# New work orders at the start and at the end of a fused attention and feed-forward kernel, with four staging buffers for raw weights in place of two

**Profile.** The page is one execution under the profiler, slowest core; times in us unless marked ns, Lnnn a source line. Parts: engine busy times, 40 slices in busy tenths (PEclk is TensorE's granted clock), DMA queues, the critical chain, the costliest instruction groups (busy, mean ns, idle before and its releaser), DMA issues.

```text
span 2811.6 us, 39966 instructions
## 1 busy us (share of the span) xinstructions
PE 2592.2 (92%) x14521; PEld 2009.7 (71%) x14536; DVE 1698.8 (60%) x2848; ACT 1195.0 (43%) x1878; POOL 694.7 (25%) x764
## 2 busy tenths in 40 slices
PE   3778889999999999999999999999999999999996
PEld 3556676777777677777777777776777777777764
DVE  4455555576666665656665666666656566656653
ACT  2444444444444444443444444444444534444431
POOL 1344442221222122222222221221222222222220
PEclk8889899999999999999999999999999999999998
DMA  4654554445443554534444454435544344444531
GB/s 132 192 186 152 168 195 144 145 133 172 156 152 110 164 182 128 163 110 160 161 151 141 133 167 158 150 113 170 175 140 151 121 159 161 144 141 131 165 98 45
DMA packets 264554, 416.17 MB, mean 148 GB/s; under 512 B 102058, under 2 KB 126634, under 8 KB 264362
## 3 DMA queue, kind: packets, MB, share of 16 engines
q1 hardware_dynamic: 264362, 413.63, 46.1%
HBM read 360.86 MB, written 52.69 MB: 147 GB/s over the span
## 4 chain that ended last, share of the span: by engine, by line
PE 83%; DVE 5%; ACT 4%; issue 3%; DMA 2%; POOL 1%; SPq 1%; DVEq 0%; ACTq 0%; POOLq 0%
PE ring L964 29%; PE pj_a L964 24%; PE pj_b L964 12%; PE ring L1178 4%; PE m L1168 2%; PE cen_q L1157 2%; PE var L1136 2%; PE cen_k L1157 1%; PE cen_k L1158 1%; PE cen_q L1158 1%; PE ring L1005 1%; ACT L886 1%; PE var L1147 1%; DVE r_parts L721 1%; PE ring L1084 1%
## 5 line engine op out<-in xcount | busy, mean ns | idle before, releaser
L700 DVE SCALAR_TENSOR_TENSOR y_q<-pj_a,conv,y_q 128x504 f32<-128x504 f32 (+2 forms) x384 | 281.7, 734 | 404.6 <-ACT y_q L881 395.5
L443 POOL TENSOR_TENSOR og_lo<-gt,og_hi 128x512 fp32r<-128x512 f32 x128 | 165.2, 1291 | 859.9 <-ACT og_hi L911 859.9
L964 PE MATMUL pj_a<-ht_hi,wg 128*128 128x512 f32 x1024 | 356.3, 409 | 2.0 <-DVE y_q L700 2.0
L964 PE MATMUL pj_a<-ht_hi,wq 128*128 128x512 f32 x1024 | 348.6, 402 | 2.8 <-DVE ht_lo L556 1.5
L964 PE MATMUL pj_b<-ht_hi,wk 128*128 128x512 f32 x1024 | 336.5, 389 | 8.4 <-DVE c_k L729 8.4
L964 PE MATMUL ring<-wo,og_hi 128*128 128x512 f32 x1024 | 321.0, 395 | 8.1 <-DMA wo<-parts_o 4.3
L964 PE MATMUL ring<-wv,ht_hi 128*128 128x512 f32 x1024 | 321.9, 395 | 0.0
L700 DVE SCALAR_TENSOR_TENSOR y_k<-pj_b,conv,y_k 128x504 f32<-128x504 f32 (+2 forms) x384 | 281.9, 734 | 63.5 <-ACT y_k L881 54.4
L869 ACT ACTIVATE sq_q<-cen_q 128x512 f32<-128x512 f32 x128 | 76.5, 598 | 441.9 <-PE cen_q L1158 441.9
L964 PEld LDWEIGHTS pj_a<-ht_hi,wq 128*128 128x128 f32 x1024 | 200.4, 196 | 48.8 <-issue 3.3
L964 PEld LDWEIGHTS ring<-wo,og_hi 128*128 128x128 f32 x1024 | 190.4, 189 | 62.2 <-issue 13.4
(11 more groups left out here) (206 smaller groups left out, 5136.7 us busy)
## 6 DMA issues: line engine op xcount, KB each, us to landing
wq<-parts_q SPq DMA_DIRECT2D x112, 512.0 KB, 3.7
wk<-parts_k SPq DMA_DIRECT2D x112, 512.0 KB, 4.4
wg<-parts_g SPq DMA_DIRECT2D x112, 512.0 KB, 3.5
wv<-parts_v SPq DMA_DIRECT2D x112, 512.0 KB, 6.3
wo<-parts_o SPq DMA_DIRECT2D x112, 512.0 KB, 5.6
keep<-keep_rows SPq DMA_DIRECT2D x256, 64.0 KB, 3.6
wo<-parts_w SPq DMA_DIRECT2D x32, 512.0 KB, 5.5
acc<-in_x_dram SPq DMA_DIRECT2D x8, 1024.0 KB, 6.7
```

Of the source, the lines that this page charges most:

```text
L443: G.tensor_tensor(og_lo[:, u % OG_RING, :], gt[:, u % GT_RING, :], og_hi[:, u % OG_RING, :].bitcast(F32), ALU.subtract).then_inc(S["oglo"], 1)
L700: V.scalar_tensor_tensor(out=yy[:, :, k:], in0=pp[:, :, :L - k], scalar=conv[:, i, h, 3 - k:4 - k], in1=yy[:, :, k:], op0=ALU.mult, op1=AL ...
L964: last = T.matmul(psum, a, b, start=start and n == 0 and m == 0, stop=stop and n == len(pairs) - 1 and m == 2)
```

**Old kernel.**

| | before |
|---|---|
| median of 3 runs | 2813.45 us (2812.87 to 2815.73) |
| the profiled execution | 2813.33 us, span 2811.6 us |
| TensorE (PE) busy | 2592.2 us, 92% of the span |
| VectorE (DVE), ScalarE (ACT), GpSimd (POOL) busy | 60%, 43%, 25% |
| granted TensorE clock, mean | 0.965 |
| chain that ended last | PE 83%, DVE 5%, ACT 4%, issue 3%, DMA 2% |

**Computes.**

```python
xc = einsum('bct,bcd->bdt', x, cond_w[subjects])
q, k = (layernorm(silu(causal_dwconv(xc @ W, taps))) for each head)   # W is Wq, Wk
v, gate, beta = xc @ Wv, silu(xc @ Wg), sigmoid(xc @ Wb + bb)
for t in range(64):
    S = (1 - beta[t]) * S + beta[t] * outer(v[t], k[t]);  o[t] = S @ q[t]
x = x + (o * gate) @ Wo
h = x @ W2.T + ((x @ A[adapter].T) @ B[adapter].T) * scaling[adapter]
gamma = mean(abs(ffn_w), axis=-1);  tern = clip(round(ffn_w / (gamma + eps)), -1, 1)
hn = h / rms(h);  s = max(abs(hn)) / 127
x = x + (clip(round(hn / (s + eps)), -127, 127) @ tern.T) * gamma * s + ffn_b
```

**Change tried.** The table of tiles is ordered anew for every group, with the turning tiles x2 and xqt and the ternary product f placed between v and o tiles. The setup of W2, A, B and the ternary weights becomes tiles of the slots 0 to 6 (FIRST_TILES). The raw weights get four buffers (the two new ones are hb, which the feed-forward part uses later), and a split block is saved three blocks later. The last group has tables of its own (LAST_TILES, END_TILES), takes W2 into the buffer of the value weights, and four slots are left after the last head where there were eleven. The diff, cut:

```diff
-    5: ([("x2", -1, None, 0), ("v", 0, 1, 0), ("x2", -1, None, 1)], [("xa", -1, None, 0), ("v", 0, 1, 1)]),
...
-    10: ([("f", -1, None, 2), ("v", 0, 2, 0)], [("f", -1, None, 3), ("v", 0, 2, 1)]),
-    11: ([("v", 0, 2, 2)], [("v", 0, 2, 3)]),
...
+    5: ([("v", 0, 1, 0), ("x2", -1, None, 0)], [("v", 0, 1, 1), ("x2", -1, None, 1)]),
+    6: ([("v", 0, 1, 2), ("xa", -1, None, 0)], [("h", -1, None, 0), ("x2", -1, None, 2)]),
+    7: ([("h", -1, None, 1), ("x2", -1, None, 3), ("v", 0, 1, 3)],
+        [("small", -1, None, 0), ("xa", -1, None, 1), ("quant", -1, None, 0), ("quant", -1, None, 1)]),
+    8: ([("h", -1, None, 2), ("h", -1, None, 3), ("xqt", -1, None, 0)], [("xqt", -1, None, 1), ("small", -1, None, 1)]),
+    9: ([("o", 0, 0, 0), ("f", -1, None, 0), ("quant", -1, None, 2), ("quant", -1, None, 3), ("o", 0, 0, 1)],
+        [("o", 0, 0, 2), ("f", -1, None, 1), ("o", 0, 0, 3)]),
+    10: ([("v", 0, 2, 0), ("xqt", -1, None, 2)], [("v", 0, 2, 1), ("xqt", -1, None, 3)]),
+    11: ([("v", 0, 2, 2), ("f", -1, None, 2)], [("v", 0, 2, 3), ("f", -1, None, 3)]),
...
-NO_BANK = ("small", "quant")
+
+FIRST_TILES = {
+    0: ([], [("ad", 0, None, 0)]),
+    1: ([("sa", 0, None, 0)], [("sb", 0, None, 0)]),
+    2: ([], [("sw", 0, None, 0)]),
+    3: ([], [("sw", 0, None, 1), ("gam", 0, None, 0)]),
+    4: ([("sw", 0, None, 2)], [("sw", 0, None, 3)]),
+    5: ([("st", 0, None, 0)], [("st", 0, None, 1)]),
+    6: ([("st", 0, None, 2)], [("st", 0, None, 3)]),
+}
+
+LAST_TILES = {
+    13: ([("o", 0, 1, 2)], [("o", 0, 1, 3), ("v", 0, 3, 0)]),
+    14: ([("v", 0, 3, 1)], [("v", 0, 3, 2), ("v", 0, 3, 3)]),
+    15: ([], [("o", 0, 2, 0), ("o", 0, 2, 1), ("o", 0, 2, 2)]),
+}
+END_TILES = {
+    0: ([("o", -1, 2, 3)], []),
+    3: ([("o", -1, 3, 0), ("o", -1, 3, 1), ("x2", -1, None, 0), ("o", -1, 3, 2), ("x2", -1, None, 1), ("o", -1, 3, 3)],
+        [("xa", -1, None, 0), ("h", -1, None, 0), ("x2", -1, None, 2), ("h", -1, None, 1), ("x2", -1, None, 3),
+         ("small", -1, None, 0), ("xa", -1, None, 1), ("quant", -1, None, 0), ("quant", -1, None, 1), ("h", -1, None, 2),
+         ("xqt", -1, None, 0), ("h", -1, None, 3), ("f", -1, None, 0), ("xqt", -1, None, 1), ("small", -1, None, 1),
+         ("f", -1, None, 1), ("quant", -1, None, 2), ("quant", -1, None, 3), ("xqt", -1, None, 2), ("f", -1, None, 2),
+         ("xqt", -1, None, 3), ("f", -1, None, 3)]),
+}
+NO_BANK = ("small", "quant", "ad", "gam")
...
-RAW_SLOTS = 2
+RAW_SLOTS = 4
+SAVE_LAG = 3
...
-    SLOTS = UNITS + 11
+    SLOTS = UNITS + 4
...
-        raw = rows_b
         tern = sb("tern", [P, KC, D], BF16)
...
+        raw = [rows_b[:, 0, :], rows_b[:, 1, :], hb[:, 0, :], hb[:, 1, :]]
+        beta_row = xq[0:H].rearrange("p a d -> p (a d)").bitcast(F32)
+        keep_row_ = xqt[0:H].rearrange("p a d -> p (a d)").bitcast(F32)
...
-        w2_src = v
...
+        w2_src, ffn_src = acc[:, 1], v[:, 1]
+        a_src, b_src, ad_src = v[:, 0, 2, :], v[:, 0, 3, :], decay
...
+        sums_out = tern[:, 0:2, :].rearrange("p k d -> p (k d)").bitcast(F32)
...
+
+            saved = [0]
+
+            def save_splits(end):
+
+                while saved[0] < end:
+                    sp.wait_ge(S["w_split"], saved[0] + 1)
+                    save(*split_order[saved[0]])
+                    saved[0] += 1
 
             def load_raw(block_):
                 name, n = block_
                 no = split_no[block_]
                 if no >= RAW_SLOTS:
                     sp.wait_ge(S["w_split"], no - RAW_SLOTS + 1)
-                    save(*split_order[no - RAW_SLOTS])
                 sp.dma_start(raw_slot(name, no), block_src(name, n)).then_inc(S[f"raw_in{no % RAW_SLOTS}"], 16)
+                save_splits(no - SAVE_LAG + 1)
 
             def load_x(g):
-                if g > 1:
+                if g == 1:
+                    sp.wait_ge(*made("sw", 0, KC - 1))
+                elif g > 1:
                     sp.wait_ge(S["out_done"], 16 * HT * (g - 1))
                 sp.dma_start(acc[:, g % 2], x_rows[g].rearrange("i p d -> p i d")).then_inc(S["x_in"], 16)
...
+            def load_last_w2(part):
+                if part == 0:
+                    sp.wait_ge(*made("v", GROUPS * SETS - 1, HT - 1))
+                sp.dma_start(block_both("v", part), parts_w2[part]).then_inc(S["wv_in"], 16)
...
-            for b in split_order[:RAW_SLOTS]:
-                load_raw(b)
             sp.dma_start(subj_row[:], subjects.rearrange("(o b) -> o b", o=1)).then_inc(S["subj_in"], 16)
             load_x(0)
-            sp.dma_start(w2_src[:, 1], ffn_w.rearrange("(t p) d -> p t d", p=P)).then_inc(S["dense_in"], 16)
-            sp.dma_start(w2_src[:, 0], W2.rearrange("(t p) d -> p t d", p=P)).then_inc(S["dense_in"], 16)
+            load_raw(split_order[0])
+            load_raw(split_order[1])
             sp.wait_ge(S["subj_in"], 16)
             sp.wait_ge(S["setup_pool"], 2)
             load_cond(0)
-            sp.dma_start(a_src, A2.rearrange("n r d -> (n r) d")).then_inc(S["setup_in"], 16)
...
+            for i, (cw, cb) in enumerate(((qconv_w, qconv_b), (kconv_w, kconv_b))):
+                sp.dma_start(conv[:, i, :, 0:4], cw.rearrange("(h p) t -> p h t", p=P)).then_inc(S["tab_in"], 16)
+                sp.dma_start(conv[:, i, :, 4:5], cb.rearrange("(h p o) -> p h o", p=P, o=1)).then_inc(S["tab_in"], 16)
             sp.dma_start(wb_raw, Wb.rearrange("(k p) h -> p k h", p=P)).then_inc(S["wb_in"], 16)
-            for i, (cw, cb) in enumerate(((qconv_w, qconv_b), (kconv_w, kconv_b))):
-                sp.dma_start(conv[:, i, :, 0:4], cw.rearrange("(h p) t -> p h t", p=P)).then_inc(S["setup_in"], 16)
-                sp.dma_start(conv[:, i, :, 4:5], cb.rearrange("(h p o) -> p h o", p=P, o=1)).then_inc(S["setup_in"], 16)
+            load_raw(split_order[2])
             for n, w, b in (("q", qn_w, qn_b), ("k", kn_w, kn_b)):
...
+            sp.dma_start(bb_col[:], bb.rearrange("(p o) -> p o", o=1)).then_inc(S["tab_in"], 16)
+
+            def save_out(g, t):
+                sp.wait_ge(*taken("f", g, t))
+                sp.dma_start(out_rows[g, t], acc[:, g % 2, t, :]).then_inc(S["out_done"], 16)
+
+            def load_late():
+                sp.dma_start(ad_src[:, 0:B].bitcast(I32), adapters.rearrange("(o b) -> o b", o=1).broadcast_to([P, B])
+                             ).then_inc(S["late_in"], 16)
+                sp.dma_start(ad_src[:, 64:65], scalings.rearrange("(n o u) -> n o u", o=1, u=1).broadcast_to([NAD, RANK, 1])
+                             ).then_inc(S["late_in"], 16)
+                sp.dma_start(a_src, A2.rearrange("n r d -> (n r) d")).then_inc(S["late_in"], 16)
+                for t in range(KC):
+                    sp.dma_start(b_src[:, t * P:(t + 1) * P].rearrange("p (n r) -> p n r", n=NAD),
+                                 B2[:, t * P:(t + 1) * P, :].rearrange("n o r -> o n r")).then_inc(S["late_in"], 16)
...
-                if h == 2 and g >= 1 and g * SETS - 1 >= SETS:
+                if h == (1 if g == GROUPS else 2) and g > 1:
                     for part in range(SET):
                         load_o(g * SETS - 1, part)
...
+                if U == UNITS - 1:
+                    for part in range(SET):
+                        load_last_w2(part)
...
+                    if U == 0:
+                        load_late()
+                    elif U == 1:
+                        sp.dma_start(w2_src, W2.rearrange("(t p) d -> p t d", p=P)).then_inc(S["dense_in"], 16)
+                    elif U == 2:
+                        sp.wait_ge(S["dense_in"], 16)
+                        sp.dma_start(ffn_src, ffn_w.rearrange("(t p) d -> p t d", p=P)).then_inc(S["dense_in"], 16)
+                    elif U == 5:
+                        sp.wait_ge(*taken("sw", 0, KC - 1))
+                        for k in range(KC):
+                            sp.dma_start(parts_w2[k], block_both("o", k)).then_inc(S["w2_out"], 16)
+                        sp.wait_ge(S["late_dve"], LATE_GAMMA)
+                        sp.dma_start(gamma_row.rearrange("(t p) -> p t", p=P), st[:, 1, :]).then_inc(S["gamma_out"], 16)
+                    if U in (H - 1, H + 2):
+                        save_splits(split_no[blocks[-1]] + 1)
                 if H <= U + 1 < UNITS:
...
+                if h in (10, 12) and 1 <= g < GROUPS:
+                    for t in range(h - 10, h - 8):
+                        save_out(g - 1, t)
                 if h == 12 and g + 1 < GROUPS:
...
+            for t in range(HT):
+                save_out(GROUPS - 1, t)
...
-            dve.wait_ge(S["setup_in"], 16 * SETUP_LOADS)
+            dve.wait_ge(S["tab_in"], 16 * TAB_LOADS)
             for n in "qk":
                 step(V.tensor_scalar(ln[n][:, 2:3], ln[n][:, 0:1], -0.5, None, ALU.mult))
-            hot = st[:, 2:4, :].rearrange("p a b -> p (a b)")
...
-            for k in range(KC):
-                dve.wait_ge(S["setup_pe"], k + 1)
...
+            def adapter_scales():
```

(181 more changed lines are left out.)

64 lines of the change are left out of this document (11 added, 53 removed), and 8 rows, old and new, of tables (SLOT_TILES, SPLIT_PARTS).

**Estimate beforehand.** The prediction took TensorE to bound the kernel in the middle, 1885 of 1950 us busy. From 2813 us it took 25 for the start, 32 for slots 0 to 18 and 20 for the end: about 2736 us, range 2700 to 2775.

**Outcome.** Change in run time: -4.5%.

The kernel after takes 2688.68 us (median of 4 runs, 2688.02 to 2689.84) against 2813.92 us before: a ratio of 0.9552, 95% interval 0.9540 to 0.9564, or 125 us less. The prediction was 2736 us with a range of 2700 to 2775; the direction was right and the size was not.

A forecast was written before the change was run, and what follows sets the result against it.

The forecast's parts named there:

- The start: Before the first projection: without the feed-forward loads ahead, projections from about 28 us, not after 50; net gain about 25 us.
- The slots in which the weights are split: Slots 0 to 18: four raw-load buffers in place of two give back part of TensorE's idle and slow-clock time, 32 us.
- the bound: Slots 0 to 18, over 350 us: about 75 us, from the same work at the middle's time per TensorE instruction.
- The middle: Stretch where TensorE is busy 1885 of 1950 us at clock 0.99: the change can win little there.
- The end: After the last head: W2 into the other buffer, o tiles ahead and x2 interleaved with o give about 20 us.
- The sum: Whole kernel: 2813 - 25 - 32 - 20, about 2736 us.
- The way to the other side: First slots paced by VectorE, ScalarE, GpSimd; setup delays them; table stalls 112 later slots half a us; about 2830 us; chance 0.03.

**Why the prediction was right in direction and too small.**

The main cause of the measured outcome is that the raw weight blocks are loaded earlier, into four buffers and ahead of the saves. With two buffers and the old order of saves put back (each split block stored ahead of the next raw load in the queue), and all else of the change kept, the kernel took 2762.44 us and not 2688.68: 73.8 of the 125.2 us. Of these, two buffers with only the order of the saves kept (2737.76 us) leave 49.1 us to the buffers and 24.7 us to the order. The second is the new order of the small tiles (2734.01 us with the old table, 45.3 us), the third the start (2716.08 us with the setup ahead of the first slot, 27.4 us). The new order at the end of the last group brought nothing by the traces (97.7 us before, 97.5 after). The single undoings add up to 73.8 + 45.3 + 27.4 = 146.5 us, 21 us more than the whole change, so the parts are not independent. One overlap is likely: with two buffers, the slots 1 to 18 took 411.5 us with the setup in them and 399.8 us in the kernel before, without it but with the old table; with four buffers the setup in them cost nothing measurable (343.0 us with it, 348.2 us without). Two buffers together with the setup first and the new table was not run, so how the 21 us divide stays open.

**The start: right.** The prediction had projections at about 28 us instead of 55, and a net gain of 25 us. They start at 29.66 us after and at 57.75 us before, the gate of head 0 ends 29.6 us sooner, and undoing the move alone cost 27.4 us. What TensorE waits for in the first 50 us is now the conditioning weights, 14.6 us, where it was the last of the setup loads, 30.8 us.

**The slots in which the weights are split: the mechanism was right, the term was mis-sized.** The prediction said that raw loads through two buffers hold ScalarE up and with it the order of all engines, set the bound at about 75 us, and took "less than half, 32 us", with no row or reason for the share. The traces show 56.8 us less in the slots 1 to 18 (399.8 to 343.0 us), three quarters of the bound, and undoing the buffers and the order of the saves alone costs 68.5 us there. ScalarE's waits for raw blocks are 103.3 us with two buffers and the old order of saves, and 15.9 us with four, all else alike. They count because every engine works through its slots in a fixed order. The trace of the kernel before shows one such chain whole at the end of slot 0, from ScalarE's split over its silu, GpSimd and VectorE to TensorE (start us, length us, instruction, and in square brackets how long the engine had waited and for what):

```profile
73.56 0.63 ACT L794 ACTIVATE wv<-rows_b 128x512 fp32r<-128x512 f32 x1 [4.29 <-DMA rows_b<-in_L_attn_Wv_dram]
75.50 0.63 ACT L886 ACTIVATE y_k<-y_k 128x512 f32<-128x512 f32 x1
76.22 0.62 POOL L439 TENSOR_SCALAR s_hi_k<-y_k 128x512 fp32r<-128x512 f32 x1 [0.69 <-ACT y_k L886]
76.87 1.74 DVE L707 TENSOR_TENSOR s_lo_k<-y_k,s_hi_k 128x512 fp32r<-128x512 f32 x1 [7.14 <-POOL s_hi_k L439]
78.67 0.80 PE L1157 MATMUL cen_k<-s_hi_k,center 128*128 128x512 f32 x1 [8.61 <-DVE s_lo_k L707]
```

TensorE lost twice, once by standing (65.4 us idle before, 24.9 after) and once by its clock (0.88 before, 0.97 after), which is worth about 22 us. The loads did not have to be faster, only earlier: the median raw load took 3.4 to 4.3 us by kind with the two buffers before, and up to 6.4 us with four (Wk into hb), and the waits shrank all the same. The Trainium skill, "DMA: Bandwidth & Descriptors", under "Rules for kernel authors", has this as issuing a DMA early and waiting on its semaphore late; the runs here agree, with 2737.8, 2696.7 and 2688.7 us for two, three and four buffers. The prediction also did not price the queue's order: with two buffers, moving the 512 KB save from ahead of the next 256 KB load to behind it gave 24.7 us by itself.

**The middle: wrong.** The prediction held that the change "can win little there", since TensorE was busy for 1885 of 1950 us at a clock of 0.99. The slots 19 to 127 went from 2237.0 to 2199.0 us, and back to 2236.5 us with the old table alone. The step that failed was to take a busy share of 97% as the end of what can be had, and so to put the new table's gain in the middle at nothing: the 3% idle were in part waits that came back in each of the groups (TensorE 2.42 us for ScalarE's copy of a turned tile, 1.98 us for VectorE's), and the fall of the clock behind the first of them (0.66 in the next five us, in each of seven groups) makes the busy time longer as well. By the rows, idle time gave 68.8 - 48.7 = 20.1 us and shorter instructions (175.9 to 174.5 ns, over 12,300) about 17 us. The Trainium skill, "TensorE: Matmul & The Clock Gate", under "HAM oscillation — how this bites in real kernels", describes waits between bursts of matmuls that bring the lower clock back each time. The traces here agree for the seven waits of 2.42 us, and not for the wait of 1.98 us in the same group, behind which the clock stayed at 1.00.

**The end: wrong.** The prediction expected about 20 us from a preloaded W2, o tiles brought ahead and the interleaving. From the last gate to the end it was 97.7 us before and 97.5 us after. TensorE's waits for the two reloads, 4.3 us for o and 4.5 us for W2, are gone, but three o tiles, 8.2 us of TensorE work, now stand between the gate and the centring of the last head, on which the whole drain hangs, and in the drain nothing is left to fill TensorE: the last o set starts 33.5 us after the gate where it was 28.0, and the clock fell (0.70 between 2600 and 2623 us after; before, 1.00 in the 21 us behind the gate and 0.84 in the next 21). So the step that failed is that tiles brought ahead shorten the end: they were what filled TensorE during the drain. With these tiles put back behind the last head the tail took 95.0 us; the 2.5 us are too few to show in the total. W2's buffer and the interleaving were not undone by themselves.

**The sum.** Of the 48 us between 125 and 77, 25 are the splitting slots, 38 the middle and 5 the start, less 20 at the end, by the traces. The way to the other side, in which the other engines and not the raw loads set the pace of the first slots and the new table adds stalls, did not come: the third buffer gave 41 us, and the new table took stalls away. Its price of about 2830 us does not follow from its own terms either: with nothing from the start and the raw loads, 20 us from the end and half a us in each of 112 slots it is 2813 - 20 + 56 = 2849 us.

**What to carry to other kernels.**

Where several engines work through one fixed order of steps, a wait of an engine that is idle most of the time (ScalarE is busy 43% here) can set the pace of all; give the load behind it one or two more buffers, put stores behind the next load in the queue (24.7 us here, with two buffers), and do not expect the second extra buffer to give what the first does (41 us, then 8). Price a busy TensorE by what the same stall costs in every period and by the clock behind it, not by its share. Before work is moved ahead of the last step of a pipeline, see whether it was filling the drain of that step.

**What was not expected of the hardware.**

A wait of TensorE of 2.42 us, in a stretch that is busy on both sides, was followed by a granted clock of 0.66 over the next five us and of 1.00 after that, in each of seven groups; a wait of 1.98 us in one of these groups was not. Over the splitting slots the clock went with the raw loads: 0.88 with two buffers, 0.90 with two and the save behind, 0.95 with three, and 0.97 and 0.95 in two traces with four.

Some raw loads took longer with four buffers than with two and the kernel was faster all the same (medians: Wk 4.2 us with two, 6.0 and 6.4 us into the old and the new buffers with four; Wv 4.3 us, then 5.6 and 6.0 us); Wg did not (3.8 us, then 3.5 and 3.6 us).
